# Score maxima without row tiles, grouped value products and filling products in an eight-core two-layer decoder

### What is the reference?

```
q_big  = einsum('bshk,hkq->bshq', (x @ Wq.T).reshape(b,s,16,128), w_kc_q)
kv_rope = kv_c * cos + rotate_half(kv_c) * sin              # 1444 x 64 keys
q_r = einsum('bshq,hqr->bhsr', q_big, W_qr)                 # the kernel folds the four
k_r = einsum('bld,hdr->bhlr', kv_rope, W_kr)                # weights of a head into score_w
attn  = softmax(einsum('bhsr,bhlr->bhsl', q_r, k_r))        # 100 x 1444 per head
ctx_c = einsum('bhsl,bld->bhsd', attn, kv_rope)
out   = einsum('bhsd,hkd->bshk', ctx_c, w_kc_kv).reshape(b,s,16*128) @ Wo.T
x = layernorm(x + out);  x = layernorm(x + silu-gated FFN(x))
```

### Which lines change?

The maxima of the next unit are no longer products of 64 rows in alternating row tiles: each contracts 128 rows (`q_hl` against the keys, which lie twice in `keyT_hi`), two heads go to two adjacent banks, and one reduction takes both. Value products are issued for two pairs at a time, after odd steps. `sums`, `query`, `out`, the norms and the FFN parts take other places in the unit. The second copy of the keys is made by a DMA (for slots 1 to 3), and the keys of slot 1 are turned in slot 0's third unit instead of before the first. The last normalisations run on ScalarE with a scale and a bias that GpSimd makes; the maxima's row is copied by ScalarE; a query needs three ScalarE copies, not five, and one more VectorE copy. One count of freed banks becomes two, one per reading engine. In the small stages and the opening TensorE makes extra products of ones into the unused accumulator bank: two bf16 products of 256 columns per count of `FILL`, whose results nobody reads.

```diff
+        FILL = {"x0_pause": 1, "oT1": 1, "ln3": 1, "normed": 2, "quant_x": 3, "quant_xT": 1, "qkv1": 1, "rope": 2, "low1": 3,
+                "qT1": 1, "kT1": 1, "kT1_pause": 4, ("a1", 0, "scores"): 2, ("a1", 0, "turn"): 2, ("a1", 1, "scores"): 2,
+                "quant_o": 3, "out_a1": 2}
+        FILL_TURN, FILL_QUERY, FILL_MAX, FILL_ROW, FILL_CHUNK = 4, 4, 2, 4, 4
...
-        EARLY_BANKS = (2, 4)
+        EARLY_BANKS = (4,)
...
-        MAX_AT = (0, 4, 6, 8, 10, UH * NPIECE, UH * NPIECE)
+
+        MAXIMA = UH // 2 * NPIECE
+        MAX_AT = (0, 1, 3, 4, MAXIMA, MAXIMA, MAXIMA)
...
+        KEYS_AT = (0, 2, 4)
...
-            if p == 1 and U >= 1:
-                uses.append([("sums", U - 1, 0)])
             if U + 1 < NU:
-                uses += [maxima_of(U + 1, k, k + 2) for k in range(MAX_AT[p], MAX_AT[p + 1], 2)]
-            if p == 3 and u == 0 and j > 0:
-                uses.append([("out", j - 1, 0)])
-            if u == 1 and j > 0 and p == 0:
+                uses += [maxima_of(U + 1, k, k + 1) for k in range(MAX_AT[p], MAX_AT[p + 1])]
+            if u == 1 and j > 0 and p == 1:
                 uses.append([("flip", j - 1, 0)])
-            if u == 1 and 0 < j < SLOTS - 1 and 0 < p <= len(FFN):
-                uses.append([(FFN[p - 1][0], j - 1, FFN[p - 1][1])])
+            if u == 1 and 0 < j < SLOTS - 1 and 1 < p <= 1 + len(FFN):
+                uses.append([(FFN[p - 2][0], j - 1, FFN[p - 2][1])])
             if u == 2 and 0 < j < SLOTS - 1 and p == 1:
                 uses.append([("down", j - 1, 0)])
-            if u == UNITS - 2 and 1 <= p <= NPIECE and 0 < j < SLOTS - 1:
-                uses.append([("keys", j + 1, p - 1)])
+            if u == UNITS - 2 and p in KEYS_AT and j < SLOTS - 1:
+                uses.append([("keys", j + 1, KEYS_AT.index(p))])
...
-            if p == 0:
-                items = chunks + [("pair", g, 0)] + everything + late
-            elif p < PAIRS - 1:
+            pairs = [("pair", g - 1, 0), ("pair", g, 0)] if p % 2 else []
+            if p < PAIRS - 1:
                 first, second, rest = uses[0] if uses else [], uses[1] if len(uses) > 1 else [], \
                     [use for group in uses[2:] for use in group]
-                items = chunks[:1] + first + chunks[1:] + second + [("pair", g, 0)] + rest + late
+                items = first + chunks + second if p == 0 else chunks[:1] + first + chunks[1:] + second + pairs
+                items += [("sums", U - 1, 0)] if p == 3 and U >= 1 else []
+                items += rest
+                items += [("query", U + 2, 0)] if p == PAIRS - 2 and U + 2 < NU else []
+                items += late
             else:
                 items = [("row", U + 1, 0)] if U + 1 < NU else []
-                items += [("pair", g, 0), ("context", U, 0)] + chunks + everything
-                items += [("query", U + 2, 0)] if U + 2 < NU else []
-                items += late
-            if j > 0 and (u, p) in NORM_AT and (j < SLOTS - 1 or u == 0):
+                items += [("out", j - 1, 0)] if u == 0 and j > 0 else []
+                items += pairs + chunks[:1] + [("context", U, 0)] + chunks[1:] + everything + late
...
-        NORM_AT = {(0, 3): "ln5", (0, 4): "ln5_end", (2, 1): "final", (2, 3): "final_end"}
+        NORM_AT = {(0, 5): "ln5", (1, 0): "ln5_end", (2, 2): "final", (2, 4): "final_end"}
...
-            return ends[:1] + [("turn", 0, 0), ("ones", 1, 0)] + late + [("query", 0, 0)] + ends[1:] \
-                + maxima_of(0, 0, UH * NPIECE) + [("row", 0, 0), ("query", 1, 0)] \
-                + [("keys", 1, n) for n in range(NPIECE)] + [("chunk", 0, 0), ("chunk", 1, 0)]
+            return ends[:1] + [("turn", 0, 0)] + late + [("query", 0, 0)] + ends[1:] \
+                + maxima_of(0, 0, MAXIMA) + [("row", 0, 0), ("query", 1, 0)] \
+                + [("chunk", 0, 0), ("chunk", 1, 0)]
...
+                banks = [(b, b + 1) for b in free if b + 1 in free] if item[0] == "max" else [(b,) for b in free]
+                banks = min(banks, key=lambda both: (max(last_in.get(b, (-1,))[0] for b in both), both))
...
+            def repeat_keys(j):
+
+                for k in range(NPIECE):
+                    sp.wait_ge(sem("key_again"), j * NPIECE + k + 1)
+                    lo, hi = chunk_at(k * CPIECE), chunk_at((k + 1) * CPIECE)
+                    sp.dma_start(keyT_hi[j][LAT:P, lo:hi], keyT_hi[j][0:LAT, lo:hi]).then_inc(sem("key_twice"), 16)
...
+            filler = ones[:].bitcast(BF16)
+
+            def fill(n):
+                for _ in range(2 * n):
+                    mm(psum[:, ACC, 0:2 * P], ident_b[:], filler)
...
+                    if what == "row" and i == 0:
+                        fill(FILL_ROW)
+                    if what == "chunk" and i == 0:
+                        fill(FILL_CHUNK)
                     if what == "front":
                         front(i, k)
+                        fill(FILL.get(k, 0))
...
-                            pe.wait_ge(sem("q_high"), (i + 1))
-                        pair, piece, odd = k // 2 // NPIECE, k // 2 % NPIECE, k % 2
+                            released(pe, ("query", i, 0))
+                            if i % UNITS == 0 and j > 0:
+                                pe.wait_ge(sem("key_twice"), 16 * NPIECE * j)
+                        heads, piece = k // NPIECE, k % NPIECE
                         lo, hi = chunk_at(piece * CPIECE), chunk_at((piece + 1) * CPIECE)
-                        rows = slice(odd * LAT, (odd + 1) * LAT)
-                        q = (q_odd if odd else q_hm)[i % 2][rows, pair * T:(pair + 1) * T]
-                        mm(out[0:T, 0:hi - lo], q, keyT_hi[j][rows, lo:hi]).then_inc(sem("work_ready"), 1)
+                        for s in range(2):
+                            h = 2 * heads + s
+                            last = mm(out[0:T, s, 0:hi - lo], q_hl[i % 2][:, h * T:(h + 1) * T], keyT_hi[j][:, lo:hi])
+                        last.then_inc(sem("work_ready"), 1)
+                        if i == 0:
+                            fill(FILL_MAX)
...
                 front(j, stage)
+                fill(FILL.get(stage, 0))
...
+                if j > 0:
+                    run(keyT_hi[j][0:LAT, lo:hi], w[0:LAT, 0:hi - lo]).then_inc(sem("key_again"), 1)
+                    return
...
+                        need_nth(act, "xnorm_rstd", i, tag, XNORMS)
+                        run(y[i][:], t[:], ACT.Identity, scale=xstat[i][:, 9:10], bias=xstat[i][:, 11:12]).then_inc(sem(tag), 1)
...
+                        elif what == "row":
+                            run(q_hm[i % 2][LAT:LAT + 1, :], w[LAT:LAT + 1, 0:UQ]).then_inc(sem("act_read"), 1)
...
-                            run(q_hm[i % 2][0:LAT, 0:HU], even)
-                            run(q_odd[i % 2][LAT:P, :], odd).then_inc(sem("q_high"), 1)
-                            run(q_hm[i % 2][0:LAT, HU:UQ], odd)
                             run(q_hl[i % 2][0:LAT, 0:HU], even)
-                            run(q_hl[i % 2][0:LAT, HU:UQ], odd).then_inc(sem("q_again"), 1)
+                            run(q_odd[i % 2][LAT:P, :], odd)
+                            run(q_hl[i % 2][0:LAT, HU:UQ], odd).then_inc(sem("q_high"), 1)
...
+                        V.tensor_copy(q_hm[i % 2][0:LAT, :], q_hl[i % 2][0:LAT, :]).then_inc(sem("q_again"), 1)
...
-                        V.tensor_reduce(pmax[:, h, p:p + 1],
-                                        w[0:T, 0:chunk_at((p + 1) * CPIECE) - chunk_at(p * CPIECE)],
-                                        AX.X, ALU.max).then_inc(sem("work_free"), 1)
-                        if k == UH * NPIECE - 1:
-                            after(item)
+                        V.tensor_reduce(pmax[:, 2 * heads:2 * heads + 2, piece:piece + 1],
+                                        w[0:T, :, 0:chunk_at((piece + 1) * CPIECE) - chunk_at(piece * CPIECE)],
+                                        AX.X, ALU.max).then_inc(sem("dve_read"), 1)
...
+                G.tensor_tensor(st[:, 9:10], st[:, 8:9], mhalf[0:T, :], ALU.pow).then_inc(sem("pool_step"), 1)
+                after_step(pool, "pool_step")
+                G.tensor_tensor(st[:, 10:11], st[:, 6:7], st[:, 9:10], ALU.mult).then_inc(sem("pool_step"), 1)
+                after_step(pool, "pool_step")
+                G.tensor_tensor(st[:, 11:12], st[:, 10:11], minus[0:T, :], ALU.mult).then_inc(norm_sem(name + "_rstd", j), 1)
```

More of the change, by code:

```diff
@@ L499, in decoder_kernel, with released @@
         numbers = {x: n for n, x in enumerate(x for x in ITEMS if x[0] in USES and x[:2] != ("turn", 0))}
+        BY_ACT = ("row", "turn", "flip")
+        act_count = {x: n + 1 for n, x in enumerate(x for x in numbers if x[0] in BY_ACT)}
+        dve_count = {x: n + 1 for n, x in enumerate(x for x in numbers if x[0] not in BY_ACT)}
+        def released(eng, item):
+            if item in act_count:
+                eng.wait_ge(sem("act_read"), act_count[item])
+            else:
```

(70 more changed lines are left out.)

57 lines of the change are left out of this document (26 added, 31 removed).

### Where does the old version spend its time?

How to read it: one execution, slowest core, us unless ns; L and a number is a source line. 1 busy time by engine, 2 the same in 40 slices (tenths; PEclk the granted TensorE clock), 3 DMA queues, 4 the chain that set the end, 5 groups by cost and what they waited for, 6 DMA issues and landing times.

```text
span 570.6 us, 9594 instructions; the slowest of 8 cores (557.7 to 570.6 us)
## 1 busy us (share of the span) xinstructions
PE 510.5 (89%) x3590; PEld 337.8 (59%) x3590; DVE 344.2 (60%) x730; ACT 238.3 (42%) x647; POOL 266.1 (47%) x251
## 2 busy tenths in 40 slices
PE   4989898968999999569999999989999989999996
PEld 3865576746677776343555556645557545544585
DVE  1576766784445666854566666577664756677243
ACT  1623441244343655242455534445443545355300
POOL 8164321253923310205598875356564267677501
PEclk9999999975556999665799999999999989999999
DMA  7940000022112226200000000000000000000000
GB/s 206 283 120 0 2 1 1 2 64 66 32 38 61 66 65 198 90 1 0 2 1 1 2 1 1 2 7 2 1 1 0 2 9 0 1 2 1 2 1 16
DMA packets 13009, 19.24 MB, mean 34 GB/s; under 512 B 2367, under 2 KB 9232, under 8 KB 12834
## 3 DMA queue, kind: packets, MB, share of 16 engines
q1 hardware_dynamic: 12962, 18.62, 11.3%
HBM read 18.20 MB, written 0.41 MB: 33 GB/s over the span
## 4 chain that ended last, share of the span: by engine, by line
PE 66%; DVE 21%; ACT 6%; issue 4%; DMA 1%; POOL 1%; SPq 0%; POOLq 0%; DVEq 0%; ACTq 0%
PE psum L570 61%; DVE pmax L1353 9%; PE psum L653 3%; ACT probsT L916 1%; DMA a_bo<-in_L_attn_bo 1%; DVE drec L1368 1%; ACT hid L916 1%; PE psum L602 1%; DVE xf_tok L1127 1%; PE psum L743 1%; DVE attn L1127 1%; DVE kblock L1288 1%; DVE stat L1119 1%; ACT q_hl L916 1%; DVE q_hl L1345 1%
## 5 line engine op out<-in xcount | busy, mean ns | idle before, releaser
L916 ACT ACTIVATE prob_ring<-psum 120x400 f32<-120x400 f32 (+2 forms) x224 | 101.2, 468 | 124.8 <-PE psum L570 122.4
L1503 POOL TENSOR_TENSOR scores<-scores,prob_ring 120x800 f32<-120x800 f32 x63 | 118.3, 1877 | 33.3 <-ACT prob_ring L916 30.1
L1353 DVE TENSOR_REDUCE pmax<-psum 100x1 f32<-100x480 f32 (+1 forms) x192 | 113.4, 649 | 15.6 <-PE psum L570 15.1
L570 PE MATMUL psum<-prob_ring,ctx_tok 120*64 120x200 f32 (+1 forms) x768 | 91.0, 360 | 0.0
L570 PE MATMUL psum<-q_hl,hid 128*120 128x400 f16 (+1 forms) x192 | 73.4, 382 | 5.9 <-ACT prob_ring L916 4.7
L570 PEld LDWEIGHTS psum<-prob_ring,ctx_tok 120*64 120x64 f32 (+1 forms) x768 | 48.3, 141 | 29.8 <-issue 13.3
L1503 POOL TENSOR_TENSOR scores<-prob_ring 121x800 f32<-121x800 f32 x16 | 30.0, 1877 | 59.9 <-ACT prob_ring L916 59.9
L570 PEld LDWEIGHTS psum<-q_hl,hid 128*120 128x120 f16 (+1 forms) x192 | 26.2, 136 | 47.3 <-issue 29.5
L570 PE MATMUL psum<-prob_ring 64*96 64x64 f32 (+3 forms) x224 | 48.8, 351 | 4.6 <-ACT score_w L916 3.8
L570 PE MATMUL psum<-q_hm,kblock 65*121 65x400 f16 (+1 forms) x144 | 48.9, 339 | 0.0
L1426 POOL TENSOR_TENSOR kblock<-expq,rows_sb 128x400 f16<-128x400 f16 x32 | 26.5, 851 | 46.6 <-PE psum L570 36.7
(11 more groups left out here) (186 smaller groups left out, 930.9 us busy)
## 6 DMA issues: line engine op xcount, KB each, us to landing
prob_ring<-in_head_w SPq DMA_DIRECT2D x16, 288.0 KB, 2.8
f_W<-in_L_ffn_W SPq DMA_DIRECT2D x2, 1024.0 KB, 11.9
prob_ring<-in_head_w SPq DMA_DIRECT2D x16, 96.0 KB, 2.9
ctx_tok<-in_ctx SPq DMA_DIRECT2D x4, 360.0 KB
a_weights<-in_a_weights SPq DMA_DIRECT2D x1, 1024.0 KB
prob_ring<-in_head_w SPq DMA_DIRECT2D x16, 64.0 KB, 3.0
f_W<-in_L_ffn_w_gate SPq DMA_DIRECT2D x1, 1024.0 KB, 6.0
a_weights<-in_L_ffn_w_up SPq DMA_DIRECT2D x1, 1024.0 KB, 8.0
```

Of the source, the lines that this page charges most:

```text
L570: return nc.tensor.matmul(out, lhsT, rhs, start=start, stop=stop)
L916: return nc.scalar.activation(out, in_, func, **kw)
L1353: V.tensor_reduce(pmax[:, h, p:p + 1], w[0:T, 0:chunk_at((p + 1) * CPIECE) - chunk_at(p * CPIECE)], AX.X, ALU.max).then_inc(sem("work_free ...
L1503: G.tensor_tensor(psums[0:K, :, :], old[0:K, :, :], prob[g % 4][0:K, :, :], ALU.add)\
```

### How fast was the old version?

| what | value |
|---|---|
| time, median of 3 runs | 575.61 us (569.07 to 579.18) |
| profiled execution, slowest of 8 cores | span 570.6 us (cores from 557.7 us) |
| busy | PE 510.5 us (89%), DVE 344.2 (60%), POOL 266.1 (47%), ACT 238.3 (42%) |
| chain that ended last | PE 66%, DVE 21% (the maxima's reduction alone 9%), ACT 6% |
| granted TensorE clock by stretch, as a share of full | to 115 us 1.00; 115 to 125 us 0.76; 125 to 175 us 0.50; 185 to 225 us 1.00; 235 to 275 us 0.50 to 0.59; 300 to 540 us 0.96 to 1.00 |
| PE busy in 115 to 125 us, 225 to 255 us, 300 to 540 us | 5.45 of 10 us; 18.92 of 30 us; 226.4 of 240 us |

### What happened to the run time?

New time over old: 0.9349, so faster.

The changed kernel takes 534.12 us (median of 4 runs, 533.69 to 534.46); the kernel before took 577.39 us (569.07 to 605.34) beside it. The ratio is 0.9349, 95% interval 0.9272 to 0.9426.

What follows compares the result with a forecast made beforehand. The prediction took the units as bound by TensorE, busy 226 of 240 us, part of that emptying and refilling the array. Its terms, 15 + 10 + 6 + 4 - 1 = 34 us, gave about 541 us, range 518 to 562 us.

Steps and rivals of the forecast that it cites:

- Net 0.2 us a step from fewer passages between tiled and untiled products: Units: fewer passages save about 0.4 us a step, lost maxima overlap adds 0.2; 20 us over 96 steps, 15 after waits.
- something that would surface after the change (5 us back): Units: waits from two banks per maximum and eight value products ahead of the exponentials take some 5 us back.
- Filling products hold the clock: Front from 120 us: gains about 20 us, fillers cost some 10; first units until 275 us gain another 5 to 8.
- The opening loses the key copies: Opening: six ScalarE key copies of 0.57 us and a few query copies go, twelve reductions become six; together 4 us.
- The longer final norm gives back 1 us: End of the kernel: the longer final norm costs 1 us of the gain.
- The way to a slower kernel: Whole kernel: half clock despite over 256 fillers at 0.2 us, untiled maxima costing 19 us, cheap passages: about 585 us; chance 0.04.

### Why was the prediction right, and where its sum was not?

The forecast was 541 us (518 to 562) from 575.6; measured were 534.1 us, ratio 0.9349 (0.9272 to 0.9426). Direction and size held. Of its terms one had the wrong cause, and two errors of size partly offset each other: the front gave less than forecast and the units more.

- **Main cause of the measured outcome: the 16 units of cross attention, 28.6 of the 38.1 us on the slowest core (318.9 to 290.3 us from the first chunk to the end).** There TensorE all but stopped waiting for the maxima on VectorE, and it passes less often between untiled products and tiled ones. In 240 us of units its loads' waits for a bank of maxima fell from 18.1 to 2.2 us, its products' waits for the row of maxima from 7.4 us to none, and its short idles without a releaser from 165 to 67. The granted clock rose with it, from 0.97 to 1.00; 3% of those 240 us is 7 us at most, by estimate. Single pieces put back into the changed kernel show what carries this. With value products after every pair it took 548.3 us (+14). With the softmax sums back ahead of the maxima, so that VectorE's reciprocal stands before them, it took 546.0 us (+12). With the last maxima in the fifth step, behind the sums, it took 555.5 us (+21). With the maxima back on row tiles it took 533.9 to 537.1 us, and with one reduction per bank 533.9 us. The first three prices sum to more than the gain: the third holds the sums' place a second time, and the moves need one another. In the kernel before, grouping alone made the units 8 us longer (328.0 us), early maxima alone some 30 us or more, at a lower clock, and both together 13 us or more (333.3 us and up). Which moves suffice for the gain stays open, since the two were not tried with the sums moved as well.

- **Net 0.2 us a step from fewer passages between tiled and untiled products, 15 us after waits.** The passages are real. With the maxima back on row tiles there were 161 short idles for 67, yet the time stayed within 0 to 3 us: two passages cost what the overlap of two tiles saves. Two untiled maxima show 0.57 us of products and an overlapped pair 0.40 us, so the overlap is some 0.2 us and a passage about 0.1 us, by estimate. The Trainium skill, "TensorEngine Tiling (Array Packing)", section Key Properties, says that a change of tiling mode drains TensorE; the trace agrees, with 0.21 to 0.37 us of idle ahead of the first load on either side. The failed step is to credit the untiling with a gain: it was a wash. Of the 20 us forecast for passages, 6 to 8 us came, from the grouping, by subtraction. The larger part of the gain came from the order of the work for VectorE, which the prediction left out. It held waits for VectorE to be something that would surface after the change (5 us back), while they were what the change took away. They could be read off the trace before: 7.4 us in 12 places for the row of maxima and 18.1 us in 34 for a bank.

- **Filling products hold the clock: 10 us net in the front, 5 to 8 us in the first units.** The mechanism was right and the size too large. The granted clock stayed at 1.00 from 115 to 400 us, where before it had been 0.50 until 155 us on one core and until about 180 us on another. Without the fillers the first query came at 223.6 to 237.4 us by core, with them at 227.7 to 229.6 us: they cost an early core 4 us and gave the last one 8 (5 us were measured between the slowest cores before and after the change). Opening and units gained 1.5 and 2.7 us on most cores. So the slowest core ended at 544.0 us without and 532.5 us with them, while half of the cores ended at 529.4 to 530.0 us without them already. The Trainium skill, "TensorE: Matmul & The Clock Gate", Part 1, has half clock as the default that activity lifts. By that rule the products of ones, which nobody reads, do as well as real ones; the trace agrees, with 0.50 in 125 to 145 us without the fillers and 1.00 with them.

- **The opening loses the key copies, 4 us.** 17.6 to 13.1 us, 4.5 us; without the fillers it took 14.6 us, so 3.0 us are the copies' and 1.5 us the fillers'. Six joined reductions took 6.50 us in the chain where eleven single ones took 6.32, so this part of the term gave nothing.

- **The longer final norm gives back 1 us.** From the last FFN product to the end of the last normalisation it was 2.5 us before and 3.2 us after: 0.7 us.

- The way to a slower kernel (clock at half in spite of the fillers, passages cheap) did not happen. Its 585 us has no sum behind it that can be redone: more than 256 fillers at 0.2 us and 19 us for the maxima would be 70 us before what falls into waits. In fact there were 312 fillers.

### What carries over to other kernels?

When several engines walk one fixed list, look for the stretch in which an in-order engine (here VectorE) has a long operation ahead of results that TensorE asks for next, and move that operation behind them; then check that whatever is regrouped does not take away the cover of another wait. Such moves are to be tried together, since here grouping alone lengthened the units by 8 us, grouping with early maxima by 13 us, and the whole change shortened them by 29 us. When one piece is put back to price it, look at what it now stands behind: the late maxima cost 21 us behind the softmax sums, which is not what they had cost before. Leaving row tiles was worth nothing by itself here, where the overlap and the passages balanced. Filling products helped the core whose clock recovered last, which is the one that counts in a time of the slowest core.

### What did the runs show of the hardware that was not expected?

- With one program the granted clock recovered at different times on different cores: in the kernel before, core 4 was at 0.83 on the mean of 145 to 175 us while core 1 was at 0.50 through all of it, and their first query products came at 223.3 and 234.1 us. With fillers all eight cores lay within 2 us. In one execution of the kernel before with grouped value products a core stayed at 0.50 to 0.55 until 270 us, although its products show as busy for 28.97 of the 30 us from 175 to 205 us; its first query came at 264.6 us, those of the others at 224.2 to 238.5 us.
- A wait of 2 us in a unit was followed by a lower clock for what came next: with the last maxima behind the softmax sums, TensorE was busy for 0.16 of the 2 us to 380 us, the granted clock was 0.61 in the next 2 us and 0.50 in the one after, and the same 16 weight loads took 2.01 us where they took 1.21 without the wait. A wait can thus cost more than its length.
- A reduction over two banks (960 values) is hardly cheaper than two of 480 behind one another: six took 6.50 us, 1.08 us each, and eleven of 480 took 6.32 us, 0.57 us each. With the reductions split again the kernel took 533.9 us.
